# Folding the pooled tiles on GpSimd in the first stage of a two-layer image kernel

## The chip, the cores and the metric

The kernel runs on one core of a Trainium2 chip. The metric is the device time of one execution in microseconds (us); the median of three runs before the change is 9063.64 us (9060.18 to 9072.75). The engines are named as the profile names them: PE is TensorE, DVE is VectorE, ACT is ScalarE, POOL is GpSimd and SP is the queue that issues the transfers.

## The reference, cut to what matters

The input is sixteen images of 1024 channels of 64 by 64 pixels, float32. Two layers are added to it in turn. The change lies in the first one, and there in the part that makes the small images and the group statistics:

```python
def _L0_conv_ref(x, w_qkv, ...):          # x is group-normalised by _gn
    xr = x.reshape(b, c, 16, 4, 16, 4).mean(axis=(3, 5))   # each 4x4 block to one value
    qkv = jnp.einsum('bchw,oc->bohw', xr, w_qkv)
    ...                                    # 8 heads of attention over the 256 pooled pixels
    out = jax.image.resize(out, (b, TD, h, w), method='bilinear')
    ...                                    # projection, batch norm
x = x + _L0_conv_ref(_gn(x), ...)
x = x + _L1_conv_ref(_gn(x), ...)
```

The kernel pools before it normalises: since the group norm is one scale and one shift for a channel, it takes the 16-pixel sums of the raw image, and from those sums and the sums of squares it makes the statistics.

## The kernel before, in words

The work is in three parts, one after the other. The first stage goes over the sixteen images and computes the pooled attention; a short second part makes the batch-norm constants and stores the low-resolution result; the third part goes over the 128 tiles (16 images, 8 tiles of 128 channels each) and does everything at full resolution. Each engine has a program written out by hand, and waits on the others by counting semaphores (`Steps`: `done` counts, `at` gives the count to wait for). An engine takes its own instructions strictly in the order written.

In the first stage a tile of an image is 128 channels by 4096 pixels (2 MB). SP loads it into one of four buffers `xr` (`load1`, the wait is at lines 360 and 361, the transfer at 362). Two engines read each tile. ACT squares it and sums the squares (`square1`, line 530). DVE sums its 4x4 blocks, 4096 values to 256 (`pool1`, line 763), and sums those to one (line 770). A buffer is loaded again once both have read it. POOL has nothing to do in this stage.

The order around these steps is the same in every image, and the tiles pooled belong to the image after the one whose attention is running. After the statistics of image b are normalised (`image1`, lines 775 to 793), DVE and ACT each take the first four tiles of image b+1 (`next_tiles`), while PE does the projections of image b (lines 1224 and 1229). DVE then copies the projections out of PSUM (lines 798 and 799), ACT squares them (538), PE sums them by head (1235, 1236), ACT takes roots (540, 541), and DVE makes the unit vectors (up to 812). Then come eight heads. In a head DVE takes the negated row maximum of the scores (`head_max`, line 816), ACT takes two exponentials with their sums (line 547), DVE inverts the sums and scales (`head_scale`, lines 821 and 824), PE transposes (1256), DVE copies (829), and PE multiplies (1266, 1270) and makes the scores of a later head (1245). In each of the first four heads one further tile is handled: DVE's program has `pool1` between `head_max` and `head_scale`, and ACT's has `square1` behind the two exponentials. Image 0 has its eight tiles pooled and squared at the very start.

So there are 128 poolings: 8 at the start, 15 times 4 in `next_tiles`, and 15 times 4 within heads.

Of the kernel before, what the change touches and what calls it, by code (L numbers as in the profile page):

```python
# [20 lines left out]
ALU = mybir.AluOpType  # L21
ACT = mybir.ActivationFunctionType
AX = mybir.AxisListType

B, CH, H, W = 16, 1024, 64, 64
PIX = H * W
P = 128
TPB = CH // P
# [5 lines left out]
PH = PW = 16  # L34
# [94 lines left out]
def begun(i):  # L129

    return not isinstance(i, int) or i >= 0


def build(nc, a, out):
# [8 lines left out]
    with ctx:  # L143
        def sb(name, cols, dt=F32, parts=P):
            return ctx.enter_context(nc.sbuf_tensor(name, [parts, cols], dt))

        def sem(name):
            return ctx.enter_context(nc.semaphore(name))

        def steps(name, names):  # L150
            return Steps(sem(name), names)
# [35 lines left out]
                  (resize, "c_resize"), (shifts, "c_shifts")]  # L187


        ARENA = 46000  # L190
        arena = sb("arena", ARENA)
        at = [0]

        def carve(cols, dt=F32, parts=P):
            n = cols if dt == F32 else cols // 2
            v = arena[0:parts, at[0]:at[0] + n]
            at[0] += n
            assert at[0] <= ARENA, at[0]
            return v if dt == F32 else v.bitcast(BF16)


        XR = 4
# [5 lines left out]
        xr = [carve(PIX) for _ in range(XR)]  # L208
        wq = carve(TPB * 3 * TD).rearrange("p (t o) -> p t o", t=TPB)
        pooled = [carve(TPB * LOW).rearrange("p (t l) -> p t l", t=TPB) for _ in range(1)] * 2  # L210
# [10 lines left out]
        oT = carve(2 * TD).rearrange("p (l d) -> p l d", l=2)  # L221
        ko = carve(2 * TD).rearrange("p (l d) -> p l d", l=2)
        junk1 = carve(PIX, BF16)

        at[0] = mark
        omean = carve(2)
# [45 lines left out]
        xl = [sem(f"x_slot{k}_landed") for k in range(XR)]  # L272
        vector_setup = steps("vector_setup", ["wfp", "zero", "sel", "selw", "max", "rsum", "s1", "p", "wp9", "taps", "c0", "c1", "wts0", "argw", "half0", "half1"])
        scalar_setup = steps("scalar_setup", ["exprow", "expcol"])
        tensor_setup = steps("tensor_setup", ["argw", "p", "const"])
        vector_pool = steps("vector_pool", ["pool", "sum"])
        scalar_squares = steps("scalar_squares", ["sq"])
        tensor_imagestats = steps("tensor_imagestats", ["stats"])
# [58 lines left out]
        def _(sp):  # L337
# [13 lines left out]
            for g in range(NG):  # L351
                s = slice(g * GC, g * GC + GC)
# [4 lines left out]
            def load1(b, s):  # L357
                n = b * TPB + s - XR
                if begun(n):
                    sp.wait_ge(scalar_squares.sem, scalar_squares.at(n, "sq"))  # L360
                    sp.wait_ge(vector_pool.sem, vector_pool.at(n, "pool"))
                sp.dma_start(xr[s % XR], x_tiles[b * TPB + s]).then_inc(xl[s % XR], 16)

            for s in range(TPB):
                load1(0, s)
            with sp.Fori(1, B) as b:
                for s in range(TPB):
                    load1(b, s)
# [89 lines left out]
        @block.gpsimd  # L458
        def _(pool):
            pool.memset(w1bd[:, :], 0.0)  # L460
            pool.memset(wpbd[:, :], 0.0)
            pool.memset(wptbd[:, :], 0.0).then_inc(zeroed, 1)

            pool.dma_start(upmat[:, :], a["c_upsample"]).then_inc(upl, 16)

            def low(b):
                for k in range(2):

                    pool.wait_ge(vector_low.sem, vector_low.at(b, f"mid{k}"))
                    pool.tensor_tensor(part[k][2], ylow[k], part[k][1], op=ALU.subtract).then_inc(pool_low.done(f"lo{k}"), 1)  # L470

            low(0)
            with pool.Fori(1, B) as b:
                low(b)


            pool.wait_ge(lows[0], 16 * (6 * B))
            pool.wait_ge(lows[1], 16 * (6 * B))
            pool.wait_ge(pool_low.sem, pool_low.at(B - 1, "lo1"))
            pool.wait_ge(tensor_low.sem, tensor_low.at(B - 1, "y1"))  # L480
            pool.memset(POWER, -0.5).then_inc(pads, 1)
            pool.memset(TP, 0.0).then_inc(pads, 1)
            pool.wait_ge(pads, 2)

            def front(i, u, first=False):

                if begun(i - 1):
                    pool.wait_ge(vector_front.sem, vector_front.at(i - 1, "cat"))
                if not first:
                    pool.wait_ge(vector_gate.sem, vector_gate.at(i - 1, "gvar"))  # L490
                    pool.tensor_tensor(SM[:, 6:7], SM[:, 4:5], POWER, op=ALU.pow).then_inc(pool_gate.done("rstd"), 1)  # L491
                rows = X[u].rearrange("p (k h s w) -> p k h s w", k=2, s=2, w=64)
                for s in range(2):
                    pool.wait_ge(vector_front.sem, vector_front.at(i, f"add{2 * s + 1}"))
                    pool.tensor_tensor(TR[:, 1024 * s:1024 * s + 1024].rearrange("p (h w) -> p h w", w=64), rows[:, 0, :, s],  # L495
                                       rows[:, 1, :, s], op=ALU.add).then_inc(pool_front.done(f"half{s}"), 1)
                n = 1024
                for k in range(5):
                    pool.wait_ge(pool_front.sem, pool_front.at(i, f"col{k - 1}" if k else "half1"))
                    dst = RC[:, 64:128] if n == 64 else TR[:, 0:n]  # L500
                    pool.tensor_tensor(dst, TR[:, 0:n], TR[:, n:2 * n], op=ALU.add).then_inc(pool_front.done(f"col{k}"), 1)  # L501
                    n //= 2
                pool.wait_ge(vector_front.sem, vector_front.at(i, "var"))
                pool.tensor_tensor(PAR[u][:, 6:7], PAR[u][:, 4:5], POWER, op=ALU.pow).then_inc(pool_front.done("rstd"), 1)

            front(0, 0, first=True)
            front(1, 1)
            with pool.Fori(1, NT // 2) as pr:
                front(2 * pr, 0)
                front(2 * pr + 1, 1)  # L510
            pool.wait_ge(vector_gate.sem, vector_gate.at(NT - 1, "gvar"))
            pool.tensor_tensor(SM[:, 6:7], SM[:, 4:5], POWER, op=ALU.pow).then_inc(pool_gate.done("rstd"), 1)
# [207 lines left out]
        def _(dve):  # L720
# [35 lines left out]
            dve.tensor_scalar(half[:, 1:2], colw[:, BFP:BFP + 1], 0.5, None, ALU.mult).then_inc(vector_setup.done("half1"), 1)  # L756

            def pool1(b, s):
                dve.wait_ge(xl[s % XR], 16 * (2 * b + s // XR + 1))
                if s == 0 and begun(b - 1):  # L760
                    dve.wait_ge(vector_imagestats.sem, vector_imagestats.at(b - 1, f"xn{TPB - 1}"))

                dve.tensor_reduce(pooled[0][:, s, :].rearrange("p (r c) -> p r c", r=PH),  # L763
                                  xr[s % XR].rearrange("p (r a c e) -> p r c a e", r=PH, a=4, c=PW),
                                  axis=AX.XY, op=ALU.add).then_inc(vector_pool.done("pool"), 1)
                dve.wait_ge(vector_pool.sem, vector_pool.at(b * TPB + s, "pool"))
                if s == 0:
                    if begun(b - 1):
                        dve.wait_ge(tensor_imagestats.sem, tensor_imagestats.at(b - 1, "stats"))
                dve.tensor_reduce(st[:, s:s + 1], pooled[0][:, s, :], axis=AX.X, op=ALU.add).then_inc(vector_pool.done("sum"), 1)  # L770
# [74 lines left out]
            def next_tiles(b):  # L845
                for s in range(EARLY):
                    pool1(b, s)

            def image_step(b, more=True):

                for h in range(HEADS):
                    head_max((b - 1) * HEADS + h, h)
                    if EARLY + h < TPB:
                        pool1(b, EARLY + h)
                    head_scale((b - 1) * HEADS + h)
                finish1(b - 1)
                image1(b)
                if more:
                    next_tiles(b + 1)
                lengths1(b)  # L860

            for s in range(TPB):
                pool1(0, s)
# [16 lines left out]
            for o in range(2):  # L880
                dve.tensor_reduce(omean[:, o:o + 1], oall[:, o, :, :].rearrange("p b l -> p (b l)"), axis=AX.X,
                                  op=ALU.add).then_inc(vector_bn.done(f"osum{o}"), 1)
# [3 lines left out]
            for k in range(4):  # L886
                o, c = divmod(k, 2)
                s = slice(c * 512, c * 512 + 512)
# [311 lines left out]
        def _(pe):  # L1200
# [249 lines left out]
            def weight_map(i):  # L1450
                if begun(i - 1):
                    pe.wait_ge(vector_back.sem, vector_back.at(i - 1, "wmap"))
                for n, (tap, d, _, _) in enumerate(SHIFT_PLAN):
                    ins = mm(bank[6][:, 0:128], TP[:, tap, 1 + d:33 + d, :].rearrange("p h g -> p (h g)"),
                             shifts[:, n * P:(n + 1) * P], start=(n == 0), stop=(n == len(SHIFT_PLAN) - 1))
                ins.then_inc(tensor_back.done("wmap"), 1)
# [119 lines left out]
```

## Time and profile before

The profiled execution took 9067.82 us, of which its span is 9066.0 us. That is 4.2 us above the median of the three runs.

| | busy, us | share of the span |
|---|---|---|
| PE | 7070.6 | 78% |
| DVE | 6304.8 | 70% |
| ACT | 5310.6 | 59% |
| POOL | 1558.1 | 17% |

The first stage runs up to about 1900 us, and the second part to about 2120 us. The shares above are averages over all three parts and say little of any one of them. The stage has to be read from its own stretch of the timeline: for each instruction, when it starts, how long it takes, and what ended the idle time ahead of it (in square brackets at the end of a row).

### The profile page before, as it was taken

Reading aid. Unit: us, or ns where it says so; the run is one execution under the profiler, and the core shown is the slowest. Engines: PE = TensorE matmul, PEld = TensorE weight load, DVE = VectorE, ACT = ScalarE, POOL = GpSimd, SP = SyncE. Lnnn points to the kernel's source line nnn. Section 1 sums busy time; section 2 is a strip of 40 time slices with the busy share of each in tenths; the row PEclk is TensorE's granted clock in tenths of the full one; section 3 lists DMA queues with packets and bytes.
Section 4 is the critical chain, followed back from the end, with each engine's and each line's share of the span. In section 5 each row is a group of like instructions: output and inputs, shape, how many; then the busy total and the mean of one; then the engine's idle time right before and its main releaser. Section 6 shows DMA issues by size and latency. Waiting matters only on the chain.

```text
span 9066.0 us, 133747 instructions
## 1 busy us (share of the span) xinstructions
PE 7070.6 (78%) x43910; PEld 5587.3 (62%) x43910; DVE 6304.8 (70%) x8715; ACT 5310.6 (59%) x6631; POOL 1558.1 (17%) x1194
## 2 busy tenths in 40 slices
PE   4777777776888788887888878888788888888887
PEld 3555555534666666666666666666666666666665
DVE  6666666567777777777777777777777777777776
ACT  4333333303666666666666666666666666666666
POOL 0000000012222222222222222222222222222221
PEclk7666666678888888888888888888888888888888
DMA  6333333234222222222222222222222222222222
GB/s 251 148 148 148 148 147 144 79 78 110 94 97 86 88 86 89 102 86 88 86 89 102 86 88 86 88 99 91 88 86 86 97 94 87 88 86 92 98 88 74
DMA packets 557431, 928.79 MB, mean 102 GB/s; under 512 B 423408, under 2 KB 457168, under 8 KB 524624
## 3 DMA queue, kind: packets, MB, share of 16 engines
q1 hardware_dynamic: 557280, 928.24, 28.7%
q8 instruction: 22, 0.36, 0.0%
q0 software_dynamic: 112, 0.05, 0.0%
q14 instruction: 17, 0.14, 0.0%
HBM read 614.67 MB, written 313.52 MB: 102 GB/s over the span
## 4 chain that ended last, share of the span: by engine, by line
issue 39%; PE 26%; POOL 16%; DVE 10%; ACT 3%; DMA 3%; SPq 2%; DVEq 0%; POOLq 0%; ACTq 0%
POOL arena L501 8%; POOL arena L495 7%; PE pair L1382 4%; PE pair L1408 4%; DVE arena L763 3%; PE pair L1489 3%; PE pair L1224 3%; DMA arena<-map_turn 2%; PE pair L1266 2%; PE pair L1270 2%; PE pair L1256 2%; PE pair L1245 1%; SPq L419 1%; PE pair L1229 1%; DVE arena L806 1%
## 5 line engine op out<-in xcount | busy, mean ns | idle before, releaser
L1382 PE MATMUL pair<-turn,arena 128*128 128x164 f32 x8192 | 1385.9, 324 | 297.9 <-ACT arena L618 297.9
L1382 PEld LDWEIGHTS pair<-turn,arena 128*128 128x128 f32 x8192 | 1262.9, 205 | 329.4 <-ACT arena L618 329.4
L1408 PEld LDWEIGHTS pair<-dft_row,arena 128*128 128x128 f32 x8192 | 1213.6, 235 | 204.4 <-ACT arena L681 186.9
L1408 PE MATMUL pair<-dft_row,arena 128*128 128x128 f32 x8192 | 1298.4, 324 | 2.6 <-ACT arena L625 1.5
L1489 PE MATMUL pair<-arena,argw 32*128 32x512 f32 x2048 | 743.3, 1108 | 632.4 <-DMA arena<-map_turn 524.9
L1144 DVE SCALAR_TENSOR_TENSOR arena<-arena 128x1024 f32<-128x1024 f32 x512 | 623.5, 1279 | 712.3 <-ACT arena L681 712.3
L976 DVE TENSOR_TENSOR arena<-arena,pair 128x1024 f32<-128x1024 f32 x512 | 624.2, 1219 | 520.8 <-PE pair L1358 509.6
L1438 PE MATMUL pair<-arena,dft_col 64*128 64x256 f32 (+1 forms) x8192 | 936.7, 378 | 0.0
L491 POOL TENSOR_TENSOR arena<-arena 128x1 f32<-128x1 f32 x127 | 69.6, 548 | 4726.2 <-DVE arena L1086 4726.2
L1489 PEld LDWEIGHTS pair<-arena,argw 32*128 32x128 f32 x2048 | 225.4, 304 | 980.7 <-DMA arena<-map_turn 556.6
L588 ACT ACTIVATE arena<-arena 128x4096 bf16<-128x4096 f32 x128 | 463.2, 3619 | 601.7 <-DVE arena L976 601.7
L1438 PEld LDWEIGHTS pair<-arena,dft_col 64*128 64x128 f32 x8192 | 771.4, 187 | 71.8
L501 POOL TENSOR_TENSOR arena<-arena 128x1024 f32<-128x1024 f32 (+4 forms) x640 | 749.8, 1172 | 50.2
L630 ACT ACTIVATE arena<-pair 128x1024 f32<-128x1024 f32 x512 | 522.9, 1022 | 401.2 <-PE pair L1408 400.0
L495 POOL TENSOR_TENSOR arena<-arena 128x1024 f32<-128x1024 f32 x256 | 604.2, 2360 | 524.6 <-DVE arena L976 524.6
L616 ACT ACTIVATE arena<-pair 128x216 f32<-128x216 f32 (+1 forms) x768 | 254.1, 331 | 587.1 <-PE pair L1382 587.1
L618 ACT ACTIVATE arena<-pair 128x768 f32<-128x768 f32 (+1 forms) x768 | 587.6, 768 | 0.0
L687 ACT ACTIVATE arena<-arena 128x1024 f32<-128x1024 f32 x512 | 585.0, 1143 | 0.0
L652 ACT ACTIVATE arena<-pair 128x1024 f32<-128x1024 f32 x512 | 522.2, 1020 | 101.7 <-PE pair L1438 86.9
L1063 DVE TENSOR_TENSOR arena<-arena 128x4096 f32<-128x4096 f32 x128 | 566.5, 4426 | 15.4
L981 DVE TENSOR_REDUCE arena<-arena 128x64 f32<-128x4096 f32 x128 | 565.7, 4420 | 4.4
L681 ACT ACTIVATE arena<-pair,half 128x1024 f32<-128x1024 f32 x512 | 542.7, 1113 | 42.9 <-PE pair L1489 41.3
(215 smaller groups left out, 12474.5 us busy)
## 6 DMA issues: line engine op xcount, KB each, us to landing
arena<-in_x SPq DMA_DIRECT2D x256, 2048.0 KB, 7.7
out<-arena SPq DMA_DIRECT2D x512, 512.0 KB, 2.6
arena<-low SPq DMA_DIRECT2D x768, 68.0 KB, 2.1
low<-arena SPq DMA_DIRECT2D x96, 256.0 KB, 2.8
map_turn<-arena SPq DMA_DIRECT2D x256, 64.0 KB, 1.6
arena<-map_turn SPq DMA_DIRECT2D x1024, 16.0 KB
arena<-in_w_qkv_t SPq DMA_DIRECT2D x1, 3072.0 KB, 12.3
low<-arena SPq DMA_DIRECT2D x96, 32.0 KB, 2.7
```

Source lines behind the costliest of these rows:

```text
L495: pool.tensor_tensor(TR[:, 1024 * s:1024 * s + 1024].rearrange("p (h w) -> p h w", w=64), rows[:, 0, :, s], rows[:, 1, :, s], op=ALU.add). ...
L501: pool.tensor_tensor(dst, TR[:, 0:n], TR[:, n:2 * n], op=ALU.add).then_inc(pool_front.done(f"col{k}"), 1)
L618: act.activation(XT[:, :, c0:c0 + n, :].rearrange("p q (a h) e -> p a h q e", h=m), src[:, :, :, 0:P].rearrange("p a h (q e) -> p a h q e" ...
L687: act.activation(SIG[r], SIG[r], ACT.Identity, bias=MEAN[u], scale=0.5).then_inc(scalar_back.done(f"mean{q}"), 1)
L976: dve.tensor_tensor(natural_rows(X[u], q), XS[:, s].rearrange("p (h w) -> p h w", w=64), pair[0][:, :].rearrange("p (h w) -> p h w", w=64) ...
L981: dve.tensor_reduce(RC[:, 0:64], X[u].rearrange("p (h w) -> p h w", h=64), axis=AX.X, op=ALU.add).then_inc(vector_front.done("rows"), 1)
L1063: dve.tensor_tensor(ggrid, grid, SHW[u][:, 64:128].unsqueeze(1).to_broadcast([P, 64, 64]), op=ALU.mult).then_inc(vector_gate.done("t1"), 1)
L1144: dve.scalar_tensor_tensor(SIG[r].rearrange("p (h w) -> p h w", w=64), SIG[r].rearrange("p (h w) -> p h w", w=64), PAR[u][:, 9:10], natura ...
L1382: ins = mm(at_, X[u][:, (c0 + c) * P:(c0 + c + 1) * P], turn[:, :], start=True, stop=True)
L1408: ins = mm(bank[2 + 2 * (k % 2) + c // 4][:, (c % 4) * P:(c % 4 + 1) * P], data, dft_row[:, :], start=True, stop=True)
L1438: ins = mm(dst[:, :, low_:32], dft_col[s, w], AH[s, 8 * k:8 * k + 8, t, 0:32 - low_], start=(low_ == 0), stop=(low_ == 1))
L1489: ins = mm(bank[2 * ARG_PAIRS[q] + e][:, :], argw[s, :], ROWS[s, q // 2, :], start=True, stop=True)
```

## The change

POOL takes over most of the pooling. For each tile it waits until the tile has landed and until ACT has squared it, and then adds, in place, the lower two rows of each block of four to the upper two (2048 columns), and then one of these to the other into a new buffer `fours` (1024 columns; there are two such buffers). DVE waits for that and sums fours of neighbouring columns, 1024 values to 256. The wait of a buffer's next load is on POOL's second addition, where it was on DVE's pooling. Before it writes `fours`, POOL waits for DVE's pooling two tiles back. The arena grows by the two new buffers and some slack; nothing else in it moves.

```diff
-        ARENA = 46000
+        ARENA = 48400
+        fours = [carve(PH * W) for _ in range(2)]
+        pool_fold = steps("pool_fold", ["twos", "fours"])
 # SP, load1
                     sp.wait_ge(scalar_squares.sem, scalar_squares.at(n, "sq"))
-                    sp.wait_ge(vector_pool.sem, vector_pool.at(n, "pool"))
+                    sp.wait_ge(pool_fold.sem, pool_fold.at(n, "fours"))
 # POOL
+            def fold1(b, s):
+                n = b * TPB + s
+                pool.wait_ge(xl[s % XR], 16 * (2 * b + s // XR + 1))
+                pool.wait_ge(scalar_squares.sem, scalar_squares.at(n, "sq"))
+                rows = xr[s % XR].rearrange("p (r a w) -> p r a w", r=PH, a=4)
+                pool.tensor_tensor(rows[:, :, 0:2], rows[:, :, 0:2], rows[:, :, 2:4], op=ALU.add).then_inc(pool_fold.done("twos"), 1)
+                pool.wait_ge(pool_fold.sem, pool_fold.at(n, "twos"))
+                if begun(n - 2):
+                    pool.wait_ge(vector_pool.sem, vector_pool.at(n - 2, "pool"))
+                pool.tensor_tensor(fours[s % 2].rearrange("p (r w) -> p r w", r=PH), rows[:, :, 0], rows[:, :, 1],
+                                   op=ALU.add).then_inc(pool_fold.done("fours"), 1)
+            for s in range(TPB):
+                fold1(0, s)
+            with pool.Fori(1, B) as b:
+                for s in range(TPB):
+                    fold1(b, s)
 # DVE, pool1
-                dve.wait_ge(xl[s % XR], 16 * (2 * b + s // XR + 1))
+                dve.wait_ge(pool_fold.sem, pool_fold.at(b * TPB + s, "fours"))
-                dve.tensor_reduce(pooled[0][:, s, :].rearrange("p (r c) -> p r c", r=PH),
-                                  xr[s % XR].rearrange("p (r a c e) -> p r c a e", r=PH, a=4, c=PW),
-                                  axis=AX.XY, op=ALU.add).then_inc(vector_pool.done("pool"), 1)
+                dve.tensor_reduce(pooled[0][:, s, :], fours[s % 2].rearrange("p (l e) -> p l e", e=4),
+                                  axis=AX.X, op=ALU.add).then_inc(vector_pool.done("pool"), 1)
```

## Rows read from the trace of the kernel before

**Rows 1.** The page's 40 slices: POOL's busy tenths, PE's granted clock in tenths.

```profile
POOL 0000000012222222222222222222222222222221
PEclk7666666678888888888888888888888888888888
```

**Rows 2.** Groups by line, 0 to 1750 us: operation, shapes, count | busy, mean ns | idle before.

```profile
L763 DVE TENSOR_REDUCE arena<-arena 128x256 f32<-128x4096 f32 x128 | 564.5, 4410 | 1.4 <-DMA arena<-in_x 0.7
...
L770 DVE TENSOR_REDUCE arena<-arena 128x1 f32<-128x256 f32 x128 | 53.7, 420 | 4.4
```

**Rows 3.** Timeline behind the normalisation (start us, duration us, engine, line, [idle before <-releaser]).

```profile
647.23 15.10 PEld L1224 LDWEIGHTS pair<-arena 128*128 128x128 f32 x64 [5.10 <-DVE arena L793]
...
647.42 0.19 ACT L530 ACTIVATION_READ_ACCUMULATOR arena<-arena 128x1 f32 x1
...
658.65 0.19 ACT L530 ACTIVATION_READ_ACCUMULATOR arena<-arena 128x1 f32 x1
...
666.35 0.68 DVE L798 COPY arena<-pair 128x512 f32<-128x512 f32 x1
666.95 0.68 DVE L799 COPY arena<-pair 128x512 f32<-128x512 f32 x1
...
669.48 1.02 PE L1235 MATMUL pair<-arena,group_ones 128*128 128x512 f32 x2
...
671.40 0.60 ACT L540 ACTIVATE arena<-pair 128x512 f32<-128x512 f32 x1 [2.68 <-PE pair L1236]
```

**Rows 4.** Timeline of the heads: the first, two more with a pooling, two without.

```profile
684.18 4.41 DVE L763 TENSOR_REDUCE arena<-arena 128x256 f32<-128x4096 f32 x1
...
688.63 0.42 DVE L770 TENSOR_REDUCE arena<-arena 128x1 f32<-128x256 f32 x1
688.72 0.20 ACT L530 ACTIVATION_READ_ACCUMULATOR arena<-arena 128x1 f32 x1
688.96 0.15 DVE L821 RECIPROCAL arena<-arena 128x2 f32<-128x2 f32 x1
...
691.77 0.68 DVE L816 TENSOR_REDUCE arena<-pair 128x2 f32<-128x512 f32 x1
...
699.77 0.68 DVE L816 TENSOR_REDUCE arena<-pair 128x2 f32<-128x512 f32 x1
...
723.37 0.68 DVE L816 TENSOR_REDUCE arena<-pair 128x2 f32<-128x512 f32 x1
...
730.96 0.68 DVE L816 TENSOR_REDUCE arena<-pair 128x2 f32<-128x512 f32 x1
```

**Rows 5.** POOL's groups by shape, whole span: count | busy, mean ns | idle before.

```profile
L495 POOL TENSOR_TENSOR arena<-arena 128x1024 f32<-128x1024 f32 x256 | 604.2, 2360 | 524.6 <-DVE arena L976 524.6
...
L470 POOL TENSOR_TENSOR arena<-arena 128x1024 bf16<-128x1024 f32 x32 | 65.6, 2049 | 2033.2 <-DVE arena L943 2033.2
L501 POOL TENSOR_TENSOR arena<-arena 128x128 f32<-128x128 f32 x128 | 59.1, 462 | 10.0
```

**Rows 6.** Timeline of the third part: a DVE instruction released by POOL.

```profile
4046.65 0.55 POOL L491 TENSOR_TENSOR arena<-arena 128x1 f32<-128x1 f32 x1 [36.13 <-DVE arena L1086]
...
4047.30 2.23 DVE L1089 TENSOR_TENSOR arena<-arena 128x1 f32<-128x1 f32 x1 [0.66 <-POOL arena L491]
```

**Rows 7.** Timeline of the start: the first square's end, the eighth tile's sum.

```profile
35.00 0.18 ACT L530 ACTIVATION_READ_ACCUMULATOR arena<-arena 128x1 f32 x1
...
69.91 0.42 DVE L770 TENSOR_REDUCE arena<-arena 128x1 f32<-128x256 f32 x1
```

**Rows 8.** PE alone by stretch: us, busy (instructions), granted clock, DMA share, GB/s.

```profile
676.00:680.00 4.00, 0.00 (x0) 0.50 0.00 0
```

**Rows 9.** By stretch: us, busy of PE, PEld, DVE, ACT, POOL, granted clock, DMA share, GB/s.

```profile
684.00:716.00 32.00, 21.84 (x65) 13.41 (x66) 26.70 (x29) 18.47 (x24) 0.00 (x0) 0.50 0.58 208
716.00:747.00 31.00, 27.86 (x85) 17.01 (x85) 8.14 (x20) 5.37 (x17) 0.00 (x0) 0.50 0.13 55
...
3000.00:9066.00 6066.00, 4885.75 (x34200) 4023.95 (x34198) 4347.68 (x6249) 4050.44 (x5038) 1293.08 (x1000) 0.85 0.25 90
```

## The prediction, made before the changed kernel ran

> **What bounds the kernel now.** I read the page's slices first, to see where POOL and the change stand in time: POOL is at 0 through the first eight slices, which hold the first stage, so whatever it is given there takes no time from work of its own [rows 1]. Then the groups by line: pooling on DVE is 128 instructions of 4.41 us, 564.5 us in all, the stage's largest group [rows 2]. That sum is what the change seems to be after, and it is not what it is worth; for that I read the timeline at the three places where a pooling stands.
>
> *Behind the normalisation.* PE loads weights for the first projections from 647.23 for 15.10 us, to 662.33. DVE copies them only at 666.35, without any idle time ahead of it, since its four poolings run up to there [rows 3]. So here DVE is late by some 4 us, and the four poolings bound the stage.
>
> *In the first four heads.* DVE's pooling runs from 684.18 to 688.59, its sum from 688.63, and `head_scale` begins at 688.96. ACT meanwhile takes the two exponentials and then the square, whose last record ends at 688.72 + 0.20 = 688.92 [rows 4]. Pooling and square lie side by side, and both start from the row maximum. A head with a pooling lasts 8.00 us (691.77 to 699.77), one without 7.59 (723.37 to 730.96) [rows 4]: the 4.41 us cost 0.41 us.
>
> *At the start.* The eight tiles end with the sum at 69.91 + 0.42 = 70.33 [rows 7].
>
> **What the change does, part by part.** POOL's fold has to wait for ACT's square, because it writes into the tile. DVE's pooling waits for the fold, and DVE takes nothing out of order. What lay side by side becomes a chain: square, fold, pooling. Behind DVE's new wait stand, in a head, `head_scale`, on which PE's transposes wait, and so all the rest of the head; behind the normalisation, the copies of the projections, on which ACT's squares and then PE's sums by head wait.
>
> *The price of a fold.* POOL's float32 addition of 1024 columns takes 2.36 us in the form with rows taken at a stride (L495), and 128 columns take 0.46 [rows 5]. That is (2.360 - 0.462) / 896 = 2.12 ns a column, so 2048 columns take 2.36 + 1024 x 0.00212 = 4.53 us. No row has that width. The upper end is twice the 1024-column price, 4.72. For the lower end the nearest row is the subtraction with a bf16 operand and result, 2.05 us for 1024 columns [rows 5], which would give 4.10 and 2.05. I take the float32 rows, as both new additions have that form. Between two POOL instructions that depend on each other lie 10.0 / 128 = 0.08 us [rows 5]. A fold is 4.53 + 0.08 + 2.36 = 6.97 us (6.23 to 7.16 by the two ends), and the next can start 0.08 after it.
>
> The Trainium skill, page "GPSIMD Engine Reference", section "Elementwise — side-by-side cycle accounting", gives 4497 ns for a float32 `tensor_tensor` add of 2048 columns, about twice VectorE's time, and keeps such work on VectorE. By it a fold would be 6.94 us and the sum below some 4 us smaller.
>
> *The new pooling on DVE.* 4096 columns took 4.41 us and 256 took 0.42 [rows 2], so 1.04 ns a column and 0.42 + 768 x 0.00104 = 1.22 us for 1024; a quarter of 4.41, 1.10, is the lower end. DVE followed a POOL instruction after 0.10 us (4047.20 to 4047.30) [rows 6]. From ACT to POOL no row has a handover; I take 0.08.
>
> *Four heads in each of 15 images.* Square ends 688.92; POOL starts 689.00 and ends 695.97; DVE starts 696.07 and ends 697.29; its sum starts 0.04 later and `head_scale` 0.33 after that [rows 4], at 697.66, where it was 688.96. That is 8.70 us a head, and the head is one chain from there on. 60 x 8.70 = 522.0 us.
>
> *Behind the normalisation, 15 times.* The first square ends at 647.42 + 0.19 = 647.61 and the fourth at 658.84 [rows 3], 3.74 apart, so POOL, at 7.05 a tile, is the slower of the two. It starts at 647.69 and ends four folds at 647.69 + 4 x 6.97 + 3 x 0.08 = 675.81. With 0.10, 1.22, 0.04 and 0.33 the copies begin at 677.50 instead of 666.35. That is 11.15 us, and PE's projections stay covered. 15 x 11.15 = 167.3 us.
>
> *PE's clock there.* PE now rests some 10 us before it sums by head. After the rest that it already has behind these sums (they end by 671.40 [rows 3]) the granted clock is 0.50, the 1.2 GHz level, at 676 to 680 [rows 8]. The two sums by head started at 669.48 and ended by 671.40, 1.9 us [rows 3]; at the lower level I take 3.8. Before, they waited some 0.7 us for PE behind ACT's square, and that goes. Net +1.2 us (0 to 2), 15 x 1.2 = 18 us. The heads are at 0.50 already [rows 9], so a longer rest there can lower nothing.
>
> *The start.* POOL can begin at 35.18 + 0.08 = 35.26 [rows 7]; eight folds end at 35.26 + 8 x 6.97 + 7 x 0.08 = 91.58; pooling and sum end at 91.58 + 0.10 + 1.22 + 0.04 + 0.42 = 93.36 instead of 70.33. +23.0 us.
>
> *Costed at nothing.* The loads: each now waits for a fold. Tile 4 + h is loaded after the fold of tile h, the first of which ends at 654.66 and the last at 675.81, and the first is squared some 11 us after that last one, so each has 40 us or more; the next image's tiles are loaded while four more heads run (DMA at 0.13 of its time from 716 to 747 [rows 9]). POOL's wait for DVE's pooling two tiles back is met before it asks, as DVE's 1.6 us a tile is far below 7. The folds don't slow DVE, because DVE waits while they run. Were a load late after all, each tile would cost what it is late by, 15 us for every microsecond if it were one tile of an image.
>
> *Sum.* 522.0 + 167.3 + 18 + 23.0 = 730.3 us on 9067.8, so 9798 for such an execution. The median lies 4.2 below the profiled one: **9794 us**. Each microsecond more or less of a fold moves this by 60 + 15 x 4 + 8 = 128 us.
>
> **The rivals.**
>
> *Only the places outside the heads pay.* If in the heads something let `head_scale` go ahead of the pooling, only 167 + 18 + 23 = 208 us would be left: 9272. Against it stands the order of DVE's program, and that 688.96 follows the sum of 688.63 without a gap [rows 4].
>
> *The fold is dearer than its upper end*, for instance because adding in place over strided rows costs POOL more than the rows show. At 8 us a fold it would be 1.03 x 128 = 132 us more: 9926. L495, with strided rows, costs what contiguous ones would by the line through 128 columns, which speaks against it; no row is in place over two such patterns.
>
> *The folds are covered, and the stage gets shorter: not slower.* Then DVE would save what its pooling costs now: up to 4.0 us behind the normalisation, where PE's projections become the limit (666.35 - 662.33 [rows 3]), and 0.41 in a head: 15 x 4.0 + 60 x 0.41 = 85 us, 8979. The mechanism is that POOL works ahead of DVE's question. Its point: in a head `fours` would have to stand by 688.96 - 0.33 - 0.04 - 1.22 - 0.10 = 687.27, and the square on which the fold waits ends at 688.92. Even a fold of no length comes 1.7 us too late, 60 times over 100 us, more than the 60 us to be had behind the normalisation. So no price of POOL makes this true; only a wrong reading of the waits would.
>
> *The clock gives it back: not slower.* The third part runs at 0.85 of full clock with PE busy 4885.75 of 6066 us [rows 9]. If more rest in the first stage raised that to 1.00, 15% of this, some 730 us, could come back where PE bounds; that would just make up the loss. Against it, the clock's slices stand at 8 from the third part's beginning to its end, whatever went before [rows 1].
>
> **How the numbers follow.** The forecast, a chain of square, fold and pooling at the prices above: 0.88. A dearer fold: 0.07. Only outside the heads: 0.03. Either of the two that are not slower: 0.02 together. The forecast's own bounds: the lower end of the fold (0.74 x 128 = 95 us) and of DVE's pooling (0.12 x 75 = 9) with no change in clock (18) give 9672; the upper end (0.19 x 128 = 24), the clock's 2 us (12), a handover to POOL longer by 0.2 us on the 75 chains (15) and some of the dearer fold give 9880. I round the range to 9680 to 9880. A measurement of this kernel can tell about 0.2%, 18 us, from no change. Slower 0.98, same 0.01, faster 0.01.
>
> **What would show it.** POOL busy in the first seven slices, with groups of about 4.5 and 2.36 us, 128 each; DVE's pooling at 1.22 us, and idle ahead of it, ended by POOL, of 696.07 - 684.18 = 12 us in each of the four heads, where now there is none; heads with a pooling at 16.7 us and those without at 7.6; the copies 30 us behind the normalisation instead of 19; the third part as it was. The forecast is wrong if the heads don't lengthen, or if the two additions cost other than the rows say.

## The result, and the profile after

The changed kernel took 9795.71 us (median of 4; 9788.4 to 9800.64) against 9068.19 us before (median of the three runs named at the beginning and a fourth of 9100.09): a ratio of 1.0795, interval 1.0767 to 1.0822 (the two medians alone give 1.0802). The forecast was 9794. The profiled executions, 9800.25 and 9067.82 us, differ by 732.4 us, where the steps had given 730.3. That close an agreement is partly luck. It shows at DVE's first memset behind the first stage, whose start is taken as the stage's end here: first of the kernel before, then of the changed one (the view of one line: durations in ns, first and last start in us).

```profile
L879 DVE MEMSET arena<- x1: 165/165/165, 1899.1 to 1899.1; 128x128 f32 x1
```

```profile
L899 DVE MEMSET arena<- x1: 165/165/165, 2610.8 to 2610.8; 128x128 f32 x1
```

The first stage is 711.7 us longer, 18.6 less than forecast. The rest of the span, in which no instruction was changed, went from 9066.0 - 1899.1 = 7166.9 to 9798.4 - 2610.8 = 7187.6 us. Over the twelve profiled kernels of this study this rest lies between 7166 and 7191 us whatever their first stage is, and the second part took 205 us in both; so I take the 20.7 us as the scatter of the third part. Below, an experiment is judged by the end of its first stage, beside its time.

POOL's and PE's clock's slices of the changed kernel, for [rows 1]:

```profile
POOL 4323233333031212121212122222222221212121
PEclk7656565565688888888888888888888888888888
```

POOL works where it was idle, and the clock of the later slices stands at 8 as before. The new groups by line, with shapes (busy, mean ns | idle before, releaser), for [rows 2] and [rows 5], DVE's of the first stage and then POOL's:

```profile
L784 DVE TENSOR_REDUCE arena<-arena 128x256 f32<-128x1024 f32 x128 | 156.2, 1220 | 1099.9 <-POOL arena L478 1099.9
L790 DVE TENSOR_REDUCE arena<-arena 128x1 f32<-128x256 f32 x128 | 53.8, 420 | 4.4
```

```profile
L474 POOL TENSOR_TENSOR arena<-arena 128x2048 f32<-128x2048 f32 x128 | 577.4, 4511 | 1562.0 <-ACT arena L551 1562.0
...
L478 POOL TENSOR_TENSOR arena<-arena 128x1024 f32<-128x1024 f32 x128 | 300.5, 2348 | 13.1 <-POOL arena L474 5.4
```

DVE's pooling fell from 564.5 to 156.2 us of work, and 1099.9 us of idle time, all of it ended by POOL, stand ahead of it; there were 1.4 before. The chain in a head is seen in the timeline of the changed kernel's second head (start, duration, [idle before <-releaser]), for [rows 4]:

```profile
808.19 0.20 ACT L551 ACTIVATION_READ_ACCUMULATOR arena<-arena 128x1 f32 x1
808.46 4.49 POOL L474 TENSOR_TENSOR arena<-arena 128x2048 f32<-128x2048 f32 x1 [9.85 <-ACT arena L551]
...
813.03 2.34 POOL L478 TENSOR_TENSOR arena<-arena 128x1024 f32<-128x1024 f32 x1
815.41 1.22 DVE L784 TENSOR_REDUCE arena<-arena 128x256 f32<-128x1024 f32 x1 [11.68 <-POOL arena L478]
816.66 0.42 DVE L790 TENSOR_REDUCE arena<-arena 128x1 f32<-128x256 f32 x1
817.00 0.16 DVE L841 RECIPROCAL arena<-arena 128x2 f32<-128x2 f32 x1
...
833.58 0.15 DVE L841 RECIPROCAL arena<-arena 128x2 f32<-128x2 f32 x1
```

The square ends at 808.39, and one after the other come the two additions, the pooling, the sum and `head_scale`. Nothing overlaps. The next head's reciprocal is 16.58 us on, where a head took 8.00. Behind the normalisation, for [rows 3]:

```profile
898.29 0.19 ACT L551 ACTIVATION_READ_ACCUMULATOR arena<-arena 128x1 f32 x1
...
928.08 0.68 DVE L818 COPY arena<-pair 128x512 f32<-128x512 f32 x1
928.68 0.68 DVE L819 COPY arena<-pair 128x512 f32<-128x512 f32 x1
...
930.58 2.07 PE L1255 MATMUL pair<-arena,group_ones 128*128 128x512 f32 x2 [10.08 <-ACT arena L559]
...
934.39 0.60 ACT L561 ACTIVATE arena<-pair 128x512 f32<-128x512 f32 x1 [3.94 <-PE pair L1256]
```

From the first square's last record to the copies it is 29.79 us instead of 18.93. PE had been idle for 10.08 us before its sums by head, and a line of them takes 2.07 us instead of 1.02. The granted clock over the sums (930.58 to 934.36) is 0.50, the 1.2 GHz level; before (669.48 to 671.40) it was 1.00, the 2.4 GHz level.

The image of [rows 3] is one of two kinds in the kernel before. This is the image ahead of it (timeline of the kernel before):

```profile
551.86 0.68 DVE L799 COPY arena<-pair 128x512 f32<-128x512 f32 x1
...
555.61 1.02 PE L1235 MATMUL pair<-arena,group_ones 128*128 128x512 f32 x2
...
557.52 0.60 ACT L540 ACTIVATE arena<-pair 128x512 f32<-128x512 f32 x1 [3.89 <-PE pair L1236]
```

Here ACT's root follows the end of DVE's second copy after 4.98 us, and in [rows 3] after 671.40 - 667.63 = 3.77. PE's first projections took 16.71 us in this image and 15.50 in that one, and the sums waited for PE. The kinds alternate; the mean over the 15 images is 4.40 us before and 5.00 in the changed kernel.

### The profile page after: what moved, and what is told of

It is laid out like the page before. It is cut to its first block, busy times and chain, and to the rows that moved or that the text cites. A ratio compares the mean times of both kernels' runs of the same rounds, so it can differ in the third digit from the quotient of the medians.

```text
span 9798.4 us, 134529 instructions
## 1 busy us (share of the span) xinstructions
PE 7128.7 (73%) x43910; PEld 5616.1 (57%) x43910; DVE 5906.0 (60%) x8715; ACT 5310.4 (54%) x6631; POOL 2438.0 (25%) x1450
## 4 chain that ended last, share of the span: by engine, by line
issue 56%; POOL 19%; PE 14%; DMA 3%; ACT 3%; DVE 2%; SPq 1%; POOLq 0%; DVEq 0%; ACTq 0%
POOL arena L522 8%; POOL arena L516 6%; PE pair L1402 4%; PE pair L1428 4%; POOL arena L474 3%; PE pair L1509 3%; DMA arena<-map_turn 2%; SPq L421 1%; POOL arena L478 1%; DMA map_turn<-arena 1%; POOL arena L525 1%; ACT arena L702 1%; ACT arena L684 1%; ACT arena L657 1%; PE pair L1487 1%
## 5 line engine op out<-in xcount | busy, mean ns | idle before, releaser
L474 POOL TENSOR_TENSOR arena<-arena 128x2048 f32<-128x2048 f32 x128 | 577.4, 4511 | 1562.0 <-ACT arena L551 1562.0
L784 DVE TENSOR_REDUCE arena<-arena 128x256 f32<-128x1024 f32 x128 | 156.2, 1220 | 1099.9 <-POOL arena L478 1099.9
L568 ACT ACTIVATE arena<-pair,arena 128x256 f32<-128x256 f32 x256 | 119.2, 471 | 1226.6 <-DVE arena L836 1226.6
L651 ACT ACTIVATE arena<-pair 128x1024 f32<-128x1024 f32 x512 | 522.9, 1022 | 404.5 <-PE pair L1428 403.7
L1276 PE MATMUL pair<-ident,arena 128*128 128x128 f32 x512 | 142.4, 433 | 625.6 <-DVE arena L844 625.6
```

The source lines that it names most:

```text
L474: pool.tensor_tensor(rows[:, :, 0:2], rows[:, :, 0:2], rows[:, :, 2:4], op=ALU.add).then_inc(pool_fold.done("twos"), 1)
L651: act.activation(AH[:, 8 * k:8 * k + 8].rearrange("p n t k -> p (n t k)"), pair[1 + k % 2][:, :], ACT.Copy).then_inc(scalar_spectrum.done( ...
```

## The experiments

### One half of the folds, and the other

First, the folds only in the heads (tiles 4 to 7 of each image):

```diff
-            for s in range(TPB):
+            for s in range(EARLY, TPB):
                 fold1(0, s)
 # likewise in the loop; tiles 0 to 3: DVE's one tensor_reduce of 4096 columns, as before
```

> Only tiles 4 to 7 of each image are folded by POOL as in the change; tiles 0 to 3 are pooled by DVE in one instruction as before. Order (my theory: square, fold and pooling have become one chain behind DVE's wait): the 60 heads with a pooling are 8.57 us longer each, as in the changed kernel, 514 us; nothing is lost behind the normalisation; the start loses about 14 us. About 9070 + 528 = 9598, heads of 16.6 us. Price (rival: the loss is POOL's slow additions, spread over all tiles alike): half of the 728 us, about 9434.

Measured: 9617.34 us, beside 9080.02 of the kernel before on the same chip; the first stage ends at 2446.0, 546.9 later than before. The heads are 16.67 us long (the first of an image 16.87), 0.1 more than in the changed kernel, as POOL's second addition follows the first after 0.18 us here instead of 0.08. The first four heads of an image take 66.84 us in the mean instead of 32.18, which makes 15 x 34.66 = 520. The start gives 13 (the first statistics come at 83.8 instead of 71.0), and some 14 lie between the heads of one image and the next, where PE's projections and closing matmuls took longer. Then the other half, with `range(EARLY)`:

> The other half: only tiles 0 to 3 of each image are folded by POOL. Order: 15 times 10.9 us behind the normalisation, 15 times 1.3 us for the sums by head at PE's lower clock, and some 12 us at the start, about 9068 + 194 = 9262, with heads of 8.0 us. Price: half of the 728 us, about 9432.

Measured: 9281.31 beside 9074.47; the first stage ends at 2088.8, 189.7 later, and the heads are 8.0 us long. The halves lose 547 and 190 us with 64 folds each, so the loss follows where a fold stands and not how much POOL does.

### Next to no fold

```diff
-pool.tensor_tensor(rows[:, :, 0:2], rows[:, :, 0:2], rows[:, :, 2:4], op=ALU.add)
+pool.tensor_tensor(rows[:, 0, 0, 0:1], rows[:, 0, 0, 0:1], rows[:, 0, 2, 0:1], op=ALU.add)
 # the second addition likewise on one column of fours
```

> All waits and the order of the change stay, but POOL's two additions take one column each (0.55 us instead of 4.51 and 2.35), so the pooled sums are left out. Order: a head still waits for the square, then 1.2 us of POOL, then 1.22 us of pooling, so it is 2.8 us longer than before, 60 x 2.8 = 170 us; behind the normalisation PE's projections cover everything, within 1 us of before; the start +2. About 9068 + 172 = 9240, slower than before although POOL does next to nothing. Price: the loss shrinks with POOL's time, 1.18 / 6.91 of 728 us = 124 at most, and DVE's 3.2 us a tile come off it: at or below 9192.

Measured: 9221.00 beside 9074.47; the first stage ends at 2048.2, 149.1 later. This kernel leaves out the pooled sums, so only its time says something. One column cost POOL 0.19 us here, less than the 0.55 that I had taken. Its heads (timeline):

```profile
635.75 0.19 POOL L477 TENSOR_TENSOR arena<-arena 128x1 f32<-128x1 f32 x1 [9.66 <-ACT arena L554]
...
645.88 0.19 POOL L477 TENSOR_TENSOR arena<-arena 128x1 f32<-128x1 f32 x1 [9.66 <-ACT arena L554]
646.14 0.19 POOL L481 TENSOR_TENSOR arena<-arena 128x1 f32<-128x1 f32 x1
646.37 1.22 DVE L788 TENSOR_REDUCE arena<-arena 128x256 f32<-128x1024 f32 x1 [5.22 <-POOL arena L481]
```

A head is 10.13 us long, 2.13 more than before with a fold of 0.45. A fold of no length would leave 1.68, beside the 1.7 of the prediction. POOL's price can't make this change a gain; the order costs time by itself. The 60 heads make 128 of the 149.1 us, and most of the rest, 51.6 - 35.5 = 16 us, is that PE's closing matmuls of an image ran at the lower clock more often (last section). Behind the normalisation the same run shows what earlier copies are worth (timeline):

```profile
714.83 0.69 DVE L822 COPY arena<-pair 128x512 f32<-128x512 f32 x1 [3.28 <-PE pair L1248]
```

```profile
721.54 1.02 PE L1259 MATMUL pair<-arena,group_ones 128*128 128x512 f32 x2
```

DVE waited 3.28 us for PE's projections, and PE's sums by head began only when PE had finished its other projections (7.07 us from 714.63). Copies that come earlier bring nothing there: from an image's statistics to its first row maximum it is 41.67 us in the mean of 15 images, and 41.34 before.

### The same folds, asked for later

```diff
-                    if EARLY + h < TPB:
-                        pool1(b, EARLY + h)
+                    if 2 <= h < 2 + TPB - EARLY:
+                        pool1(b, EARLY + h - 2)
```

> The change, with one edit: DVE pools tile 4 + h two heads later, in heads 2 to 5. POOL does the same folds. Order: the folds of the heads (done 11.6 us into a head) are ready when DVE asks (15 us on), so the heads fall to about 7.6 us; left are the places outside the heads, 163 + 19 + 20 us. About 9260, with DVE's idle time ahead of the pooling gone in the heads. Price: POOL's time is the same, so nothing changes, about 9796.

Measured: 9220.06 beside 9074.47; the first stage ends at 2045.4, 565.4 earlier than in the changed kernel. POOL does exactly the same work. What the heads lost lay in DVE's wait, in program order ahead of `head_scale`. The time lies 40 us below the 9260 expected, because the heads came out shorter than before: the first four take 29.52 us instead of 32.18, and the first alone, now without a pooling, 4.6. In the second head there is something new (timeline):

```profile
765.38 4.53 POOL L474 TENSOR_TENSOR arena<-arena 128x2048 f32<-128x2048 f32 x1 [25.50 <-ACT arena L551]
...
766.54 5.94 DVE L844 TENSOR_SCALAR arena<-arena 128x256 f32<-128x256 f32 x2
```

The two scalings of a head, 0.62 us together, take 5.94 when POOL is adding. An experiment below takes that up.

### The price of a fold, up and down

```diff
+                pool.wait_ge(pool_fold.sem, pool_fold.at(n, "once"))
+                pool.tensor_tensor(...)                 # the second addition once more, the same
```

> The change with the second addition done twice, so a fold is 2.34 + 0.08 = 2.42 us longer. Order: every fold lies on the chain, 60 in heads, 15 x 4 behind the normalisation and 8 at the start: 128 x 2.42 = 310 us more than the changed kernel, about 10106. If only the heads' folds are on the chain, 60 x 2.42 = 145 more, about 9941.

Measured: 10105.35 beside 9071.55; the first stage ends at 2936.6, 325.8 later than in the changed kernel. All 128 folds are on the chain; of the 16 us above 310, POOL's gap after the first addition is 8 (0.16 instead of 0.10 in the mean of 128), and PE's closing matmuls, which ran at the lower clock more often (47.7 us of busy time in their group instead of 39.0; last section), may be the rest. The other way, DVE sums the 2048 columns that the first addition leaves:

```diff
-                pool.tensor_tensor(fours[s % 2]..., rows[:, :, 0], rows[:, :, 1], op=ALU.add)
-                dve.tensor_reduce(pooled[0][:, s, :], fours[s % 2]..., axis=AX.X, op=ALU.add)
+                dve.tensor_reduce(..., xr[s % XR].rearrange(...)[:, :, :, 0:2], axis=AX.XY, op=ALU.add)
```

> POOL does only the first addition (4.5 us), DVE sums the 2048 columns left (about 2.28 us instead of 1.22). Order: a head is 2.42 - 1.06 = 1.4 us shorter than in the changed kernel, 82 us; behind the normalisation the copies come 8.6 us earlier and PE rests little, so the sums by head keep the higher clock: some 10.4 us, 156 in all; the start 14 us. About 9796 - 252 = 9544. If DVE's time counted for as much as POOL's, a tile would gain 1.4 us everywhere, 174 us, about 9620.

Measured: 9534.68 beside 9071.55; the first stage ends at 2360.0, 250.8 earlier than in the changed kernel, against 252 expected. PE's sums by head take the short time again there.

### PE kept busy while POOL folds

```diff
+                for t in range(20):
+                    mm(bank[4][:, 0:LOW], wq[:, t % TPB, 0:P], xn[:, t % TPB, :], start=True, stop=True)
                 pe.wait_ge(scalar_qkv.sem, scalar_qkv.at(b, "sq"))
```

> The change, with 20 matmuls of 256 columns put behind the projections of each image, written into a bank that the sums by head overwrite; they only keep PE busy while POOL folds. Clock (my theory): the sums by head run at 2.4 GHz, 1.9 us instead of 4.0, so ACT's roots follow DVE's second copy after 3.8 us instead of 5.03, 15 x 1.26 = 19 us less, about 9777; to be read from the timeline, as the total tells it barely. Rival (the sums wait on ACT's square and not on the clock): 5.03 us as in the changed kernel, 9796.

Measured: 9777.39 beside 9071.55. The total agrees by chance: the first stage ends at 2606.3, only 4.5 us earlier. At its place PE's clock does what was expected (timeline: DVE's second copy, PE's first sums, ACT's first root):

```profile
923.31 0.68 DVE L819 COPY arena<-pair 128x512 f32<-128x512 f32 x1
...
925.14 1.12 PE L1257 MATMUL pair<-arena,group_ones 128*128 128x512 f32 x2
...
927.16 0.60 ACT L561 ACTIVATE arena<-pair 128x512 f32<-128x512 f32 x1 [2.08 <-PE pair L1258]
```

The granted clock over the sums (925.14 to 927.13) is 1.00 instead of 0.50, and a line of them takes 1.12 us instead of 2.07. The root follows the copy's end after 3.17 us instead of 5.03, 15 x 1.86 = 28 us; 19 had been expected from the 3.77 us of [rows 3], in which the sums still wait for PE's projections. The last image has no poolings behind its normalisation, so there the added matmuls only delay the sums by head (the way from its statistics to the end of the stage is 120.5 us instead of 111.5), and the closing matmuls of an image ran at the lower clock more often (53.3 us of busy time in their group instead of 39.0).

### No wait on the square

POOL adds into the buffer of fours only, so it need not wait for ACT:

```diff
-                pool.wait_ge(scalar_squares.sem, scalar_squares.at(n, "sq"))
 # the change's two additions go; the wait for DVE's pooling two tiles back now stands ahead of the first of these
+                four = fours[s % 2]...
+                pool.tensor_tensor(four, rows[:, :, 0], rows[:, :, 1], op=ALU.add)
+                pool.tensor_tensor(four, four, rows[:, :, 2], op=ALU.add)
+                pool.tensor_tensor(four, four, rows[:, :, 3], op=ALU.add)
```

> POOL adds the four rows into the buffer of fours by three additions of 1024 columns (3 x 2.35 + 2 x 0.08 = 7.2 us, more than the change's 6.9), leaves the tile as it is, and so needs no wait on ACT's square: it folds as soon as a tile has landed. Everything else is as in the change. Order: the folds are done before DVE asks; the first head of an image is some 3 us shorter than before, the next three 0.4 each, 15 x 4.3 = 65 us; behind the normalisation PE's projections are the bound, +-0; the start loses 20 us. About 9068 - 45 = 9023. Price: POOL takes 7.2 us a tile, so at least the changed kernel's 9796.

Measured: 9129.85 beside 9071.55; the first stage ends at 1961.6, 62.5 later than before where 45 earlier was expected. 649 of the 711.7 us are gone, with POOL's additions still there. Of the 107 us by which the expectation was missed, some 80 lie in the heads: the first four of an image take 33.2 us where 27.9 were expected. Another 25 lie behind the normalisation (1.7 us an image: PE's sums begin 1.1 us later, and why is not shown; DVE's scaling of 1024 columns takes 1.26 us instead of 0.69 beside an addition) and 9 at the closing matmuls, while the start lost 13 instead of 20. What happens in the heads is this (timeline of the first head):

```profile
841.98 2.35 POOL L476 TENSOR_TENSOR arena<-arena 128x1024 f32<-128x1024 f32 x1 [12.82 <-DVE arena L785]
842.27 0.15 DVE L842 RECIPROCAL arena<-arena 128x2 f32<-128x2 f32 x1
842.46 4.09 DVE L845 TENSOR_SCALAR arena<-arena 128x256 f32<-128x256 f32 x2
844.40 2.00 POOL L478 TENSOR_TENSOR arena<-arena 128x1024 f32<-128x1024 f32 x1
846.48 2.00 POOL L480 TENSOR_TENSOR arena<-arena 128x1024 f32<-128x1024 f32 x1
```

DVE's pooling frees the buffer, POOL starts to add at once, and the two scalings that come next end only with POOL's first and second addition. The view of the scaling's line (ns, least/median/most) tells it for all 256, of this kernel and of the change, where DVE asks for nothing while POOL adds:

```profile
L845 DVE TENSOR_SCALAR arena<-arena x256: 346/356/2160, 137.4 to 1944.0; 128x256 f32<-128x256 f32 x128
```

```profile
L844 DVE TENSOR_SCALAR arena<-arena x256: 346/352/357, 158.1 to 2593.1; 128x256 f32<-128x256 f32 x128
```

The Trainium skill, page "SBUF — State Buffer", section "Who interferes with whom", says that a DVE instruction in a two-port mode, which a `tensor_scalar` can enter, and a GpSimd instruction shut each other out for a whole instruction, and that `tensor_reduce` is not touched on this chip. The runs agree with both: up to 2160 ns for the scaling, and 1.21 to 1.22 us for the pooling beside an addition as well as alone. In which mode the scaling ran, no trace here shows.

### Two versions without the loss

Both fold only tiles 4 to 7 of images 1 to 15, and leave the start and the place behind the normalisation to DVE. The first keeps the change's fold and asks two heads later:

> POOL folds only tiles 4 to 7 of images 1 to 15, in place and behind the square as in the change, and DVE asks for them two heads later; all other tiles are pooled by DVE in one instruction as before. Order: the heads as in the run where DVE asked later, 29.5 us for the first four instead of 32.2, and no loss elsewhere: 15 x 2.7 = 40 us faster than before, about 9030. In the second head DVE's scaling should again stand behind POOL's additions (5.9 us instead of 0.62). Rival (the folds cost something that asking later doesn't hide): at or above 9070.

Measured: 9018.68 us beside 9080.02: a ratio of 0.9931, interval 0.9916 to 0.9946. The first stage ends at 1855.6, 43.5 earlier than before. That this is near the 40 expected is luck. The first four heads take 27.5 us in the mean and not 29.5, a gain of 70: in the second head only the first scaling waits for POOL (3.51 us, the pair 3.78 instead of 5.94), as POOL's second addition comes 0.18 us behind the first here and DVE's second scaling starts in between, and the head stays at 7.59 us in 14 of 15 images. At the image's end 23 us went again, where PE's closing matmuls ran at the lower clock (their group was busy for 56.5 us instead of 35.5). The second version uses the three additions. POOL folds the first two tiles of an image as they land, behind the normalisation, and begins each of the other two only after a scaling:

```diff
+                    pool.wait_ge(vector_head.sem, vector_head.at((b - 1) * HEADS + s - EARLY - 2, "scale1"))
```

> POOL folds only tiles 4 to 7 of images 1 to 15, by three additions into the buffer of fours and without a wait on the square; the first two of an image as they land, behind the normalisation, the other two only once DVE has scaled the first and the second head (a wait on that), so that no addition runs while DVE scales. If what cost the run with an own buffer its gain is that DVE's scaling stands still beside POOL's additions (4.1 us instead of 0.62 in each of four heads), it is 0.62 here, the first head is some 3 us shorter than before and the next three 0.4 each: 15 x 4.3 = 65 us faster than before, about 9005. If it was POOL's time itself, the heads stay at 8.3 us and the kernel at or above 9070.

Measured: 9036.97 beside 9080.02: 0.9952, interval 0.9938 to 0.9966, where 9005 was expected. The first stage ends at 1866.9, 32.2 earlier. Both gains are under 1%, and clear of the scatter by their intervals. The heads of the second version (timeline: first scaling, POOL's first addition, second scaling):

```profile
675.36 0.62 DVE L859 TENSOR_SCALAR arena<-arena 128x256 f32<-128x256 f32 x2
676.05 2.36 POOL L481 TENSOR_TENSOR arena<-arena 128x1024 f32<-128x1024 f32 x1 [15.39 <-DVE arena L859]
...
680.35 2.37 DVE L859 TENSOR_SCALAR arena<-arena 128x256 f32<-128x256 f32 x2
```

The first scaling is free, as meant. The second comes only 5 us after it, since the first head has become so short, and still waits for an addition; there is slack for that. The first four heads take 27.8 us (672.98 to 700.76) where they took 32.2 (683.58 to 715.77), 15 x 4.4 = 66 us as expected. About half was lost again, the larger part at the image's end, where PE's closing matmuls ran at the lower clock (granted 0.50 from 738.50 to 742.60); DVE waits for them (timeline):

```profile
742.89 0.69 DVE L877 TENSOR_TENSOR arena<-arena,pair 128x512 f32<-128x512 f32 x1 [3.99 <-PE pair L1319]
```

This wait was 2.21 us in most images of the kernel before; 15 x 1.78 = 27 us. Some 10 us more went behind the normalisation, where the roots come 5.06 us behind the copies in the mean instead of 4.40.

## Why the prediction was right, and where it missed

*The chain in the heads.* Forecast 8.70 us a head, measured 8.58, 515 us of the stage's 712. That it is the order that costs, and not the mere amount of POOL's work, is shown by the two halves, by the fold of one column and by the later question; once the order puts a fold on the chain, each microsecond of it counts, as the doubled addition shows.

*The price of a fold.* Forecast 4.53 + 0.08 + 2.36 = 6.97, measured 4.51 + 0.10 + 2.35 = 6.96 in the mean and 4.49 + 0.08 + 2.34 = 6.91 in the heads. The line through POOL's rows held at twice the widest of them. That the strided rows of L495 cost what contiguous ones would could not be read from that line, as it was drawn through L495; the third part's 1024 contiguous columns (L501 of the kernel before), 2.36 us too, show it. Two of POOL's rows lie off the line (256 columns took 1.12 us and 64 took 0.64), for which the prediction gave no reason. The 4497 ns for 2048 columns that the Trainium skill gives, page "GPSIMD Engine Reference", section "Elementwise — side-by-side cycle accounting", agree with the 4.51 us measured. DVE's pooling was forecast at 1.22 us and took 1.22.

*Behind the normalisation.* Forecast 11.15, measured 29.79 - 18.93 = 10.86, 163 us. *PE's clock there*: forecast 1.2, and 5.03 - 3.77 = 1.26 beside the image of [rows 3]. The sums take 3.8 us instead of 1.9 as forecast, and the run that keeps PE busy shows that it is the clock. But the net cost was taken from one image. In the other kind the sums had waited longer for PE's projections, so the mean over the 15 is 5.00 - 4.40 = 0.60, 9 us: half of the term.

*The start.* Forecast 23.0; the sum of the eighth tile ended at 90.66 instead of 70.33, 20.3 us. The first fold began at 33.82 instead of 35.26, since the first tile landed earlier in this execution.

*The sum.* 515 + 163 + 9 + 20 = 707; with 5 us at the closing matmuls, which the forecast did not have (272.1 us before, 277.1 now, from the eighth heads to the next statistics), it is 712, and the stage's end says 711.7. The forecast's 730.3 was 2.6% too much: 9 us in the clock's term, 7.5 in the heads, 4.4 behind the normalisation and 2.7 at the start, less those 5. In the heads a fold was 0.06 us shorter, and its handovers took 0.07 and 0.04 us where I had taken 0.08 and 0.10. The third part's scatter then made up the 20 us.

*Costed at nothing.* The loads were not late: ACT's squares waited for them 17.4 us in all, where it was 14.3 before. The first square of a head comes 21.8 us behind the last fold ahead of it (926.45 to 948.21), and not 11.

*What it missed.* The reading that DVE's four poolings bound the stage behind the normalisation, by some 4 us, is wrong: the sums by head that follow wait for PE's own projections, which end only at 669.6. I had used that wait of 0.7 us in the clock's term and not seen that it takes the gain away. So the rival of the covered folds was priced wrongly, 60 us too high there. In the heads it was priced too low: 1.6 us an image, where the run with timed folds shows 4.4, because in the first head PE stands idle ahead of its transposes and gains all that DVE gains. The verdict on that rival, that only a wrong reading of the waits would make it true, stands. That the folds don't slow DVE was right for this kernel only, because DVE stands still meanwhile; with the wait gone DVE's scalings wait for POOL, and with the own buffer the heads took 8.28 us instead of 8.00.

## What to carry to other kernels

Before work is moved to an idle engine, write down what must be finished before it can start and what is queued behind the one who will wait for it: two steps that lay side by side, here 4.41 and 3.8 us, became a chain of 12 because the moved one writes in place. The cheapest repair is to ask later: the same folds, asked for two heads on, gave back 565 of 712 us. When the helper then really runs beside the engine that it relieves, look at the longest and not only the median duration of that engine's instructions.

## What the runs showed that was not expected

DVE's scaling of 256 float32 columns, 0.35 us, took up to 2.16 us beside POOL's additions of 1024 columns and up to 3.68 beside those of 2048 (the run that asks two heads later and folds only in the heads). The pooling, a reduction, took 1.22 us either way.

POOL's additions of 1024 columns took 2.36 us as the first of three and 2.00 as the second and third; in the third part, with both inputs and the output in one buffer, 2.36. I didn't try what makes the difference.

The granted clock of the closing matmuls of an image differs from kernel to kernel, though nothing about them was changed. Their group of 128 (L1284 of the kernel before) was busy for 35.5 us before, 39.0 in the changed kernel, 32.0 where only the question comes two heads later, 51.6 with the fold of one column and 58.7 with timed folds. At the lower level (granted 0.50) eight of them last 3.78 us, at the higher (1.00) 2.00. What the heads and PE's rests in them have to do with it is not shown; no run here settles what decides it.
